# A mega-kernel of hyper-network, mixture of experts, AdaLN and ternary FFN: W_dec turned on chip, early memory laid out anew, block 6's FFN in the experts' banks

### What is the reference?

```python
# layer 0: a per-sample weight from a hyper-network, then 8 experts, top 2
U = (mu @ W_dec + b_dec).reshape(B, IN_DIM + 1, K)      # mu: 128 x 64, W_dec: 64 x (129*30)
param = einsum('bik,kj->bij', U, V)
out = einsum('bsd,bde->bse', x, param[:, :-1]) + param[:, -1][:, None]
gate = xf @ Wg.T + bg; w = softmax(top_k(gate, 2))
o = gelu(xf @ W1[e].T + b1) @ W2[e].T + b2              # e = 0..7, H = 256; the top two are mixed
# layer 1: AdaLN-like conditioning, then the FFN
cat = [w0*h, w1*t, w2*m, w3*n, w4*r, w5*s]              # w = softmax(aw); h, t, s layer norms with gathered g, b
y = ln(silu(cat @ int_W1 + int_b1) @ int_W2 + int_b2)
g = silu(y @ w1.T * w1_s) * (y @ w2.T * w2_s)           # 128 -> 512, ternary weights
g = gelu(g @ h1.T * h1_s); g = gelu(g @ h2.T * h2_s)    # 512 -> 512, twice
out = g @ w3.T * w3_s                                   # 512 -> 128
```

### Which lines change?

Four things change. (1) DVE and ScalarE copy W_dec into `Wp`, in which the 129 columns of one k lie side by side, and the 30 products take their weights from there. `Wp` lies in the memory of h1s and h2s, whose loads now wait until U is out of the banks; earlyP is loaded once W_dec is in, x of blocks 1 to 4 behind it on ScalarE's queue, W2T on SyncE's. (2) The early tiles are laid out in another order, so the waits that guard the reuse of their memory differ. (3) The six weighted copies of int_W1 and that of int_W2 are made on ScalarE instead of DVE. (4) Block 6's FFN ("r") runs in banks 0 to 2, with a G of its own in the memory of mG; block 7's q half follows it there, and its p half follows block 5 in FB. The lists of all engines are ordered anew.

```diff
+        Wp = hs[0:MU + 1, 0:KR * (D + 1)].rearrange("m (k i) -> m k i", k=KR)
+        TAIL = {"r": Tail(1, slice(0, T), 0, mGs[:, 0:FC, :], bank[0:3], 0),
+                "p": Tail(0, half[0], 0, G, FB, (NB - 2) * USES),
+                "q": Tail(1, half[1], 1, mGs[:, 0:FC, :], bank[0:3], USES)}
+
+        def tail_bank(j, use):
+            return j.ring[(j.at + use) % 3][:, 0:j.cols.stop - j.cols.start]
 ...
 # PE, the products of U
-            pe.wait_ge(ld_wd, 48)
-            wd = Wd[0:MU + 1, :].rearrange("m (i k) -> m k i", k=KR)
             for k in range(KR):
+                if k % 8 == 0:
+                    pe.wait_ge(wd_even, k // 8 + 1)
+                elif k % 8 == 4:
+                    pe.wait_ge(wd_odd, k // 8 + 1)
 ...
-                mm = pe.matmul(bank[k // 4][:, (k % 4) * B:(k % 4 + 1) * B], wd[:, k, 0:D], muT[:, :], start=True, stop=True)
+                mm = pe.matmul(bank[k // 4][:, (k % 4) * B:(k % 4 + 1) * B], Wp[:, k, 0:D], muT[:, :], start=True, stop=True)
 ...
 # SyncE
-            lx(1)
-            lx(2)
-            load(h1s[:, :], A["h1T"], ld_w[1])
-            load(h2s[:, :], A["h2T"], ld_w[2])
-            load(xTr[0][:, :], A["xT"][:, 3 * T:5 * T], ld_x[0])
             load(xTr[1][:, :], A["xT"][:, 5 * T:8 * T], ld_x[1])
+            load(W2[:, :, :].rearrange("p n d -> p (n d)"), A["W2T"], ld_w2)
             load(w3s[:, :], A["w3T"], ld_w[3])
+            sp.wait_ge(u_even, 4)
+            sp.wait_ge(u_odd, 4)
+            load(h1s, A["h1T"], ld_w[1])
+            load(h2s, A["h2T"], ld_w[2])
 ...
 # ScalarE
+            act.wait_ge(setup0, 1)
+            act.wait_ge(ld_wd, 48)
             load(earlyP[:, :], A["earlyP"], ld_small)
-            load(W2[:, :, :].rearrange("p n d -> p (n d)"), A["W2T"], ld_w2)
+            wd = Wd[0:MU + 1, :].rearrange("m (i k) -> m k i", k=KR)
+            for q in range(1, 8, 2):
+                act.activation(Wp[:, 4 * q:min(4 * q + 4, KR), :], wd[:, 4 * q:min(4 * q + 4, KR), :], ACT.Copy).then_inc(wd_odd, 1)
+            for b in (1, 2):
+                load(keep[b][:, :], A["xT"][:, b * T:(b + 1) * T], x_in[b])
+            load(xTr[0][:, :], A["xT"][:, 3 * T:5 * T], ld_x[0])
 ...
+            def ws_():
+
+                act.wait_ge(aw_ready, 1)
+                act.activation(wint[:, :], iW2, ACT.Copy, scale=0.5)
+                for n, dst in enumerate((wmix[:, 3, :], wmix[:, 1, :], wsc[:, 2, :], wsc[:, 3, :], wsc[:, 4, :], wmix[:, 2, :])):
+                    ins = act.activation(dst, iW1[:, n, :], ACT.Copy, scale=aw_e[:, n:n + 1])
+                ins.then_inc(wsc_ready, 1)
 ...
 # VectorE
-                for n in range(6):
-                    ins = dve.tensor_scalar(wsc[:, n, :], iW1[:, n, :], aw_e[:, n:n + 1], None, ALU.mult)
-                ins.then_inc(wsc_ready, 1)
-                dve.tensor_scalar(wint[:, :], iW2, 0.5, None, ALU.mult)
 ...
-                dve.tensor_copy(wmix[:, 1, :], wsc[:, 1, :])
-                dve.tensor_copy(wmix[:, 2, :], wsc[:, 5, :])
-                dve.tensor_copy(wmix[:, 3, :], wsc[:, 0, :]).then_inc(small_src, 1)
 ...
+            dve.wait_ge(ld_wd, 48)
+            for q in range(0, 8, 2):
+                dve.tensor_copy(Wp[:, 4 * q:4 * q + 4, :], wd[:, 4 * q:4 * q + 4, :]).then_inc(wd_even, 1)
```

The end of PE's list, before and after:

```diff
-                (7, "H0 H1 ~F1 -O6 -O7 ~F2 -XT =Z ~F3 B H2 H3 =Y H4 O0 ~F4 ~F5 ~F6 ~F7 H5 H6 O1 -Tt =YT H7 ~F8 ~F9 ~F10 ~F11 H8 -Ts "
-                    "O2 H9 H10 ~F12 =F0 O3 H11 -Th =F1 -Z =F2 H12 O4 H13 =F3 H14 O5 -Y H15 =F4 =F5 =F6 =F7 O6 O7 =F8 =F9 -YT XT "
-                    "=F10 =F11 =F12 -F0 -F1 Tt -F2 Ts Th -F3 Z -F4 -F5 -F6 -F7 Y -F8 -F9 -F10 YT -F11 Fq0 -F12 Fq1 Fp0 Fq2 Fp1 Fq3 "
-                    "Fp2 Fq4 Fp3 Fq5 Fq6 Fq7 Fp4 Fp5 Fp6 Fp7 Fq8 Fq9 Fq10 Fp8 Fq11 Fp9 Fp10 Fp11 Fq12 Fp12"),
+                (7, "H0 ~F2 H1 -O6 H2 -O7 H3 =Th H4 ~F3 B H5 -XT H6 =Z ~F4 H7 ~F5 ~F6 ~F7 =Y H8 O0 ~F8 ~F9 -Tt ~F10 -Ts H9 ~F11 H10 "
+                    "=YT O1 -Th O2 H11 ~F12 H12 =F0 -Z H13 H14 =F1 O3 H15 -Y =F2 O4 O5 =F3 O6 O7 -YT =F4 XT =F5 =F6 =F7 -Fr0 Tt Ts "
+                    "=F8 -Fr1 =F9 =F10 -Fr2 =F11 Th -Fr3 Z -Fr4 Y -Fr5 -Fr6 -Fr7 YT =F12 -Fr8 -Fr9 Fp0 -Fr10 Fp1 -Fr11 Fp2 Fq0 "
+                    "-Fr12 Fp3 Fq1 Fq2 Fp4 Fp5 Fq3 Fp6 Fp7 Fq4 Fq5 Fq6 Fq7 Fp8 Fp9 Fp10 Fp11 Fq8 Fq9 Fq10 Fq11 Fp12 Fq12"),
```

More of the change, by code:

```diff
@@ L1 @@
+from collections import namedtuple
 from contextlib import ExitStack
@@ L17 @@
 MASKED = -3.0e38
+Tail = namedtuple("Tail", "s cols n G ring at")
 class Chain:
@@ L135, in build @@
         sa, syT = sz, sth
+        muT = sb("muT", [MU + 1, B], stack=early)
+        Vk = sb("Vk", [KR, P], stack=early)
+        onesf = sb("onesf", [2, P], stack=early)
+        pair = sb("pair", [32, BB], stack=early)
+        aw_e = sb("aw_e", [P, 6], stack=early)
+        awx = sb("awx", [P, 4], stack=early)
+        sbn = sb("sbn", [P, 3, 6], stack=early)
+        smv = sb("smv", [P, 3, 2], stack=early)
+        sve = sb("sve", [P, 3], stack=early)
+        srs = sb("srs", [P, 3], stack=early)
+        b2f = sb("b2f", [64 + 3 * E, P], stack=early)
         tab8f = sb("tab8f", [NI, P], stack=early)
@@ L141, in build @@
         ib2s = [sb(f"ib2s_{p}", [1, P], F32R, stack=early) for p in "hl"]
-        b2f = sb("b2f", [64 + 3 * E, P], stack=early)
-        pair = sb("pair", [32, BB], stack=early)
+        w3s = sb("w3s", [P, 512], stack=early)
+        xTr = [sb(f"xTr{i}", [P, w * T], stack=early) for i, w in enumerate((2, 3))]
+        Uall = sb("Uall", [P, 32 * B], stack=early)
+        w12s = sb("w12s", [P, 1024], stack=early)
+        hs = sb("hs", [P, 4096], stack=early)
+        h1s, h2s = parts(hs, 2048, 2048)
+        Wp = hs[0:MU + 1, 0:KR * (D + 1)].rearrange("m (k i) -> m k i", k=KR)
         keepB = sb("keepB", [P, 2 * E], stack=early)
         desc8 = keepB[:, E:2 * E]
-        muT = sb("muT", [MU + 1, B], stack=early)
-        Vk = sb("Vk", [KR, P], stack=early)
         G8 = sb("G8", [KA, E], stack=early)
@@ L173, in build @@
         early.close()
-        mG = [sb(f"mG{i}", [P, HC, T]) for i in range(NMG)]
+        mGs = sb("mG", [P, NMG * HC, T])
+        mG = [mGs[:, i * HC:(i + 1) * HC, :] for i in range(NMG)]
         gcm, gp = [None, None], [None, None]
         gcm[0] = sb("gcm0", [P, TT, 3 * P])
+        ct = sb("ct", [P, T])
         gp[0] = sb("gp0", [P, TT, 2 * P])
@@ L181, in build @@
         xh, tt, ss, hh = [norms[:, i, :, :] for i in range(4)]
-        gp[1] = sb("gp1", [P, TT, 2 * P])
-        gcm[1] = sb("gcm1", [P, TT, 3 * P])
-        ct, cs_, ch = [sb(f"c{k}", [P, T]) for k in "tsh"]
+        cs_, ch = [sb(f"c{k}", [P, T]) for k in "sh"]
         TH = sb("TH", [P, T])
@@ L193, in build @@
         nmr = sb("nmr", [P, 3, TT])
+        gp[1] = sb("gp1", [P, TT, 2 * P])
+        gcm[1] = sb("gcm1", [P, TT, 3 * P])
         fin = [sb(f"fin_{p}", [P, T], F32R) for p in "hl"]
@@ L260, in build, with tail_lo, tail_layer_done @@
         half = [slice(h * T2, (h + 1) * T2) for h in range(2)]
[L262 to L271, removed]
+        TAIL = {"r": Tail(1, slice(0, T), 0, mGs[:, 0:FC, :], bank[0:3], 0),
[3 more added lines that the diff above has]
+            return j.ring[(j.at + use) % 3][:, 0:j.cols.stop - j.cols.start]
+        def tail_lo(eng, j, k):
+            eng.wait_ge(p_lo[j.s], j.n * (FC + 4) + (k + 1 if k < FC else FC + (k - FC) // 2 + 1))
+        def tail_layer_done(eng, j, layer):
+            if j is TAIL["r"]:
+                eng.wait_ge(n_mm, (NB - 3) * NMM + (2 * FC, 3 * FC, NMM)[layer - 1])
+            else:
+                eng.wait_ge(p_mm[1], (2 * FC, 3 * FC, NMM)[layer - 1])
+        staged = (w12s[:, :], h1s, h2s, w3s[:, :])
         split = (w12, h1w, h2w, w3)
         def weights_done(eng, *ns):
-            eng.wait_ge(w_lo, max((1, 4, 3, 2)[n] for n in ns))
+            eng.wait_ge(w_lo, max((1, 2, 3, 4)[n] for n in ns))
         def wide(v, n):
@@ L395, in _ @@
             load(keepB[:, :], A["keepB"].partition_broadcast(P), ld_const)
-            load(states[:, :, :], A["states"], ld_state)
-            load(earlyB[:, :], A["earlyB"].partition_broadcast(P), ld_state)
             for dst, src in ((iota8[32:40, :], "iota8"), (iota8[40:48, :], "iota8"), (ixall[:, :, :], "ixall"), (ib2f[:, :], "int_b2"),
@@ L400, in _ @@
                 load(dst, A[src], ld_state)
+            load(states[:, :, :], A["states"], ld_state)
+            load(earlyB[:, :], A["earlyB"].partition_broadcast(P), ld_state)
             nm, nc_ = A["msg"].shape[0], A["ctg"].shape[0]
@@ L467, in lx @@
             def lx(b):
[L468 to L469 removed]
+                sp.wait_ge(stored[b % 3], 16 * (b // 3))
                 load(keep[b % 3][:, :], A["xT"][:, b * T:(b + 1) * T], x_in[b % 3])
@@ L483, in store, with store_tail @@
                 load(out[:, b * T:(b + 1) * T], keep[b % 3][:, :], stored[b % 3])
-            def store_half(h, b):
-                sp.wait_ge(p_out[h], 1)
```

(136 more changed lines are left out.)

91 lines of the change are left out of this document (30 added, 61 removed), and 110 rows, old and new, of the table ORDER.

### What did one profiled run look like?

How to read it: one execution, slowest core, us unless ns; L and a number is a source line. 1 busy time by engine, 2 the same in 40 slices (tenths; PEclk the granted TensorE clock), 3 DMA queues, 4 the chain that set the end, 5 groups by cost and what they waited for, 6 DMA issues and landing times.

```text
span 465.1 us, 5952 instructions
## 1 busy us (share of the span) xinstructions
PE 440.2 (95%) x1897; PEld 290.1 (62%) x1897; DVE 331.5 (71%) x699; ACT 274.9 (59%) x487; POOL 139.8 (30%) x135
## 2 busy tenths in 40 slices
PE   8997898999999999999999999999999998699796
PEld 4974354554456775676576756775676566457596
DVE  1269979899997986758767867687966745723853
ACT  0325565664686685648765864684786555525674
POOL 0004137965247800145038101273300072101000
PEclk9569899889999999999999999999999999679999
DMA  8951236446225324104315232116011021000000
GB/s 246 386 216 55 108 99 194 169 137 200 92 93 164 86 89 132 51 12 148 109 73 158 72 94 68 37 58 198 1 48 60 32 73 41 23 0 1 23 1 24
DMA packets 16845, 45.04 MB, mean 97 GB/s; under 512 B 3209, under 2 KB 5166, under 8 KB 16238
## 3 DMA queue, kind: packets, MB, share of 16 engines
q1 hardware_dynamic: 12528, 31.77, 20.8%
q0 software_dynamic: 3584, 10.49, 7.4%
q10 hardware_dynamic: 703, 2.40, 1.4%
HBM read 40.64 MB, written 4.03 MB: 96 GB/s over the span
## 4 chain that ended last, share of the span: by engine, by line
PE 75%; DVE 14%; ACT 7%; issue 3%; POOL 1%; ACTq 0%; DVEq 0%; POOLq 0%
PE bank L720 21%; PE bank L618 20%; PE bank L666 6%; PE bank L705 6%; PE bank L610 5%; PE bank L795 3%; PE bank L756 3%; PE bank L634 2%; PE bank L782 2%; DVE mG L1114 2%; ACT mG L857 2%; PE bank L673 1%; DVE bn L1124 1%; PE bank L523 1%; POOL rstd L1378 1%
## 5 line engine op out<-in xcount | busy, mean ns | idle before, releaser
L618 PE MATMUL bank<-mG,W 128*128 128x512 f32 x256 | 123.8, 614 | 2.0 <-DVE mG L1114 2.0
L857 ACT ACTIVATE mG<-bank,keepP 128x512 f32<-128x512 f32 x128 | 85.0, 683 | 38.3 <-PE bank L610 28.5
L1378 POOL TENSOR_TENSOR rstd<-ve,mhalf 128x4 f32<-128x4 f32 x24 | 34.1, 1422 | 207.3 <-DVE ve L1130 207.2
L1114 DVE TENSOR_TENSOR mG<-mG,gwbs 128x1024 f32<-128x1024 f32 x64 | 78.3, 1232 | 5.5 <-ACT mG L857 4.1
L618 PEld LDWEIGHTS bank<-mG,W 128*128 128x128 f32 x256 | 49.2, 196 | 46.0 <-issue 40.7
L610 PE MATMUL bank<-ts,A 96*128 96x512 f32 x128 | 66.1, 546 | 3.1 <-ACT mG L857 2.0
L921 ACT ACTIVATE G<-bank,keepP 128x512 f32<-128x512 f32 x56 | 37.9, 692 | 38.2 <-PE bank L720 37.5
L720 PE MATMUL bank<-hA_h,h1w_h 128*128 128x512 f32 x112 | 45.7, 408 | 0.4 <-ACT G L921 0.4
L720 PE MATMUL bank<-hB_h,h2w_h 128*128 128x512 f32 x112 | 45.3, 404 | 0.7 <-DVE hB_l L1204 0.7
L720 PE MATMUL bank<-hB_l,h2w_h 128*128 128x512 f32 x112 | 43.9, 392 | 0.0
L720 PE MATMUL bank<-hA_l,h1w_h 128*128 128x512 f32 x112 | 43.9, 392 | 0.0
(11 more groups left out here) (223 smaller groups left out, 795.9 us busy)
## 6 DMA issues: line engine op xcount, KB each, us to landing
gwbs<-gate_w SPq DMA_DIRECT2D x32, 512.0 KB, 3.9
keep<-xT_in SPq DMA_DIRECT2D x8, 256.0 KB, 4.2
outT<-keep SPq DMA_DIRECT2D x7, 256.0 KB, 2.1
t_split<-tsS SPq DMA_DIRECT2D x7, 192.0 KB, 3.9
ts<-t_split SPq DMA_DIRECT2D x7, 192.0 KB, 2.6
W1T<-W1T_in SPq DMA_DIRECT2D x1, 1024.0 KB, 9.7
W<-W2T_in ACTq DMA_DIRECT2D x1, 1024.0 KB, 13.4
h1s<-h1T_in SPq DMA_DIRECT2D x1, 1024.0 KB, 14.1
```

The costliest lines, as they stand in the source:

```text
L618: mm = pe.matmul(OACC[:, :], W2[:, e * HC + c, :], mG[n % NMG][:, c, :], start=False, stop=(e == E - 1 and c == HC - 1))
L857: act.activation(mG[e % NMG][:, c % HC, :], HM[n % 2][:, :], ACT.Gelu, bias=b1c[:, c:c + 1]).then_inc(m_gelu, 1)
L1114: dve.tensor_tensor(mG[n % NMG][:, :, :], mG[n % NMG][:, :, :], gwb[(n // 2) % 2][:, n % 2, :].unsqueeze(1).broadcast_to([P, HC, T]), ALU. ...
L1378: step(pool.tensor_tensor(rstd[:, n, :], ve[:, n, :], mhalf[:, :], ALU.pow))
```

### How long did it take before?

| | |
|---|---|
| time, median of 3 runs | 469.55 us (469.19 to 469.98) |
| profiled execution, its own time | 467.34 us |
| its span | 465.1 us |
| PE busy | 440.2 us (95%) |
| weight loads (PEld) busy | 290.1 us (62%) |
| DVE busy | 331.5 us (71%) |
| ACT busy | 274.9 us (59%) |
| POOL busy | 139.8 us (30%) |
| mean granted PE clock | 0.952 |

### Faster or slower?

Run time went down by 4.3%.

The kernel after takes 455.11 us (median of ten runs, 445.50 to 457.74); the kernel before, timed beside it, takes 469.13 us. The medians stand at 455.11 / 469.13 = 0.970. The interval of the comparison is 0.9568, [0.9485, 0.9652]; it lies lower because it leaves out most runs of the kernel after, whose clock dropped more than in its two fastest. The profiled execution took 453.88 us, close to the median.

The account below looks back on a forecast made before the run. TensorE is busy 95% of the span, so only stretches where PE idles, runs at the lower clock or is held by something else can shrink: 6 + 1.5 + 5 + 2 = 14.5 us, 469.55 - 14.5 = 455 us, range 448 to 463.

Parts of the forecast that it names:

- 6 (turning W_dec): Front, the 60 passes making U: side-by-side columns save 8.8 us, 6 us net after copy, later earlyP and half clock.
- 1.5 (weighting): From 40 to 55 us, where DVE is busy 14.53 of 15 us: six multiplies and several copies leave it, 1.5 us.
- 5 + 2 (the end): 390 to 445 us: block 6's FFN fills waits of blocks 5 and 7, 5 us of idle time and 2 us of clock.
- the step that took the pace of dense loads at full clock: U at the front: turned passes run at the late dense 128x128 loads' 114 ns, so 60 take about 6.8 us.
- the other copies run ahead of PE and cost nothing: U at the front: only the first turning copy, 0.6 us, delays PE; the others run on two engines ahead of it.
- time won in U is won for the kernel: U at the front: the 8.8 us saved, less costs, was counted as 6 us net off the kernel's time.
- DVE is full, so what leaves it is gained: From 40 to 55 us: DVE is busy 14.53 of 15 us, so moving multiplies and copies off it gains 1.5 us.
- The way to the other side: Front and end: late earlyP and x loads, half clock and new waits give about 472 us; chance of slower 0.06.

Follow-up runs that it names:

- the first order: The kernel after, with block 6's FFN back in FB and the common G and the last turn's lists as in the kernel before: 468.35 us.

### Why was the prediction right, and where it was wrong?

**The total was right, its parts were not.** 455 us were predicted and 455.11 measured, but of the sum 6 (turning W_dec) + 1.5 (weighting) + 5 + 2 (the end) the first two terms brought nothing that shows, and the gain came from a larger end, 9.6 us, and from 3.8 us at the front that neither of the two named parts brought. That these add up to the forecast within 0.1 us is luck.

**The main cause is block 6's FFN in banks 0 to 2 with its own G, together with lists that bring its input in time.** Before, PE idled 4.3 us from 390 to 400 us on block 5's waits, with block 6's FFN locked out by FB and G, and then ran at the 1.2 GHz level (granted clock 0.50) for 13.6 us. After, block 6's first steps lie in those waits, and PE is full at granted clock 1.00 from 385 to 405 us. Counted at equal work of TensorE, the lead over the kernel before grows there from 3.4 to 15.4 us; 2 us are given back later. With block 6's FFN back in the common banks and buffer the kernel took 468.35, 467.76 and 468.71 us in three orders of the end, 13 us more than 455.11 and as much as the kernel before. At nearly the same mean clock (0.978 to 0.983) the best execution spans 443.6 us with the new end and 453.3 or more without, and at 0.955 to 0.956 it is 450.4 against 463.7 to 466.8 us, so the gain isn't luck with the clock. All three orders also lost time where old and new lists meet, so the banks and the buffer by themselves may be worth less than 13 us; behind its seam the first order lost 4.8 us. The prediction counted 5 us of idle time and 2 us of clock. From about 369 us before and 365 after to the end, the time fell from 96.0 to 86.6 us, PE's idle time from 13.9 to 10.3 and the time at half clock from 17.8 to 12.3 us. So 3.6 us are idle time; the clock is worth 2.7 us by an estimate (5.5 us less at half clock, at which work takes at most twice as long); the remaining 3 us counted as busy before, and what held PE in them is not shown. That the matmuls stay the same and the gain is waits and clock was right; the term of 7 us was undersized by 2.6 us.

**The new end does not pay by itself.** With it alone on the old kernel the time was 475.25 us with the whole last turn of the lists in the new order, and 469.15 us with only the part behind block 7's experts in the new order, against 469. In the second, block 6's input came 3.8 us too late for PE, the clock fell, and 12 us won afterwards only made good the loss. The prediction spoke of the banks and the buffer and took the lists for granted.

**Turning W_dec: the term of 6 us failed first at the step that took the pace of dense loads at full clock.** The pitch of 114 ns was about right where it applied: the first eight turned passes start every 112 ns. The strided passes start every 244 ns at either clock (the prediction read 200 and 220 ns, from slices that count a pass on both sides of an edge), and from that it took that the clock hardly matters. Once the columns lie side by side it does: 53 of the 62 passes of the kernel after run at granted clock 0.50 and start every 214 ns, 30 ns less than the strided ones and not 130. The clock fell at 12.9 us, after PE had been idle for 1.38 and 1.05 us with eight narrow passes between; but it fell in the kernel before too, at 13.9 us, with PE counted as busy throughout, so the idle time is not shown to be the cause. The second step that failed is that the other copies run ahead of PE and cost nothing: PE waited 1.05 us for ScalarE's first (1.2 us each, behind a table load of 1.3 us). With a start 1.0 us later as well, which the four other traces with turned columns don't have, U ended at 25.74 us instead of 26.06. Where the clock fell later, the turning gave more: U took 12.6 to 15.3 us from first to last pass in five traces with turned columns, and 16.4 to 16.7 in five with strided ones. The third step is that time won in U is won for the kernel: with the strided columns put back alone it took 453.5 us, no longer than with the turned ones. The spread of the executions hides up to some 3 us here, but not the 6 us of the prediction; where the time won in U goes is not shown.
**Weighting on ScalarE: 1.5 us forecast, nothing seen.** With the seven operations back on VectorE the kernel took 453.89 us (450.34 to 455.51), a spread that alone doesn't exclude 1.5 us. VectorE is nearly full from 40 to 55 us, but a lead at that point is not yet a gain. Between 76 and 83 us a GpSimd instruction of 4.5 to 5.1 us starts, and a gate product of PE waits for GpSimd's copy of tsS behind it. In the run with the weighting on VectorE a lead of 7.0 us shrank to 1.9 us there, PE's wait alone being 3.7 us; in the kernel after a lead of 5.5 us shrank to 1.4, with a wait of 2.8 us. The step that failed is "DVE is full, so what leaves it is gained"; that this wait is where the saving went is inferred from the two traces, and no run takes the wait away.

**The front's 3.8 us** of lead, read at equal work some 270 us into the kernel, are there in every kernel with the new lists up to that point (2.4 to 6.5 us) and missing in both with the old ones (0.3 us ahead, 2.0 behind). A part may be clock: the kernel before had run 27.3 us at half clock by then, the kernel after 20.5; but the first order with block 6 in the common banks, with 27.3 us too, is still over 2 us ahead. Neither the turning nor the weighting is seen to carry the lead, and with the old order of the loads 3.3 us of it are still there. That leaves the new lists and the memory laid out anew, which shifts waits; these two were not taken apart, so the cause of this part stays open.

**The way to the other side** was that late loads, idle PE and half clock would make 472 us. PE waited for none of the early loads after U. The idle PE and the half clock did come in a kernel whose lists fit together badly: the kernel before with the new end and the whole last turn in the new order idled 3.77 us at 324 us, ran 10.2 us at half clock, and reached 475.25 us.

### What carries over to other kernels?

A resource that locks one block's work out of another block's waits (banks in a ring, one scratch buffer) can be worth doubling at the end of a pipeline, where little else is left to fill them; but take the order with it, since the second place is empty until its input is ready. A matmul paced by a slow operand read can look indifferent to the clock (244 ns at both levels) where the fast read is not (112 and 214 ns), so price it at the clock that the stretch will have. Before crediting time saved on a full engine, find the next wait that everything meets, and ask whether the saving passes it. And one trace of each kernel is not enough where the clock falls inside the stretch: the same turned products took 12.6 us in one execution and 15.3 in another.

### What did the runs show that was not expected?

Executions of the same kernel differ, along with the clock, by more than most of the effects under study: the kernel after ran from 445.5 us at a mean granted clock of 0.978 to 457.7 us at 0.947.

A GpSimd TENSOR_TENSOR of 32x512 that takes 1.27 us in the median of seven took 4.84 us once in the kernel after, and it was this one that PE waited for. It is not that instruction that is slow: in nine of the ten traces one GpSimd instruction that starts between 76 and 83 us takes 4.5 to 5.1 us, whichever stands there. It was a gather in the kernel before (4.50 us) and with the weighting on VectorE (5.14), the copy of tsS with U strided (4.90), and a product of 128x4 with the loads in the old order (4.72); in this last one the gate product was already through, and PE waited 2.4 us for ScalarE's copy of an expert's result instead. What holds GpSimd there is not shown.
